# Fused non-local attention, linear attention and expert routing: three score buffers, one value bank and one side bank in PSUM, and sampled scores in four column groups

## What was changed

Three score buffers of two banks each take six of the eight PSUM banks, and scores are issued three tiles ahead. One bank holds the values; ScalarE copies it out (`keep_values`) behind the first exponential of the next block. One bank is left for all units; denominators and output projection become units of the plan, the reciprocal is written beside the denominators in that bank, and a unit waits until the one before it is read. The places of units in the plan are changed, and ScalarE reads its units one tile after their issue instead of two. A sampled score tile, one 128x128 matmul before, is made by four matmuls of 32 queries each, in four column groups.

```diff
+AHEAD = 3
 BATCH, BATCHES = 3, 3
 COLS = HW // 2
-DEN_AT, PROJECT_AT = 4, 11
...
-        recip, y_one = sb("recip", [P, QG]), sb("y_one", [P, QG])
+        y_raw, y_one = sb("y_raw", [P, QG]), sb("y_one", [P, QG])
...
-        s_ps = [ps(f"s_ps{b}", [P, 2, 512]) for b in range(2)]
-        y_ps = [ps(f"y_ps{b}", [P, 512]) for b in range(2)]
-        u_ps = [ps(f"u_ps{b}", [P, 512]) for b in range(2)]
+        s_ps = [ps(f"s_ps{b}", [P, 2, 512]) for b in range(AHEAD)]
+        y_ps, u_ps = ps("y_ps", [P, 512]), ps("u_ps", [P, 512])
...
+        SHIFT_AT = ((7, 9, 19, 24, 26, 29), (70, 72, 74, 78, 80, 86))
         for j in range(2):
             for u, (kind, what) in enumerate(shift_units):
-                plan.append((j * PAIR_TILES + 9 + 32 * u // UNITS, kind, (1 - j, u, what), "v"))
-
-        IN_AT, SUM_AT, CENTRE_AT, SQUARE_AT = (15, 63), (20, 68), (22, 70), (27, 76)
-        VAR_AT, RSTD_AT, NORM_AT, BACK_AT = (34, 83), (39, 88), (42, 93), (46, 98)
+                at = SHIFT_AT[j][u] if sample else SHIFT_AT[j][0] + 28 * u // UNITS
+                plan.append((at, kind, (1 - j, u, what), "v"))
+
+        IN_AT, SUM_AT, CENTRE_AT, SQUARE_AT = (13, 64), (20, 70), (22, 71), (27, 76)
+        VAR_AT, RSTD_AT, NORM_AT = (34, 84), (38, 87), (41, 89)
+        BACK_AT = ((48, 50, 52), (92, 96, 98))
+        DEN_AT, PROJECT_AT = 4, 11
         for r in range(2):
             plan += [(IN_AT[r] + 2 * i, "in", (r, i), "a") for i in range(NT // 3)]
-            plan += [(BACK_AT[r] + 2 * i, "back", (r, i), "a") for i in range(NT // 3)]
-        plan += [(46, "gram", (), "v"), (49, "gram_v", (), "a"), (52, "mix", (), "v")]
-        plan += [(57 + 2 * c, "mixed", (c,), "v") for c in range(NCH)]
-        plan += [(104 + 2 * c, "logits", (c,), "v") for c in range(COLS // 2 // LCH)]
+            plan += [(BACK_AT[r][i], "back", (r, i), "a") for i in range(NT // 3)]
+        plan += [(44, "gram", (), "v"), (46, "gram_v", (), "a"), (54, "mix", (), "v")]
+        plan += [((56, 60, 62)[c], "mixed", (c,), "v") for c in range(NCH)]
+        plan += [(103 + 2 * c, "logits", (c,), "v") for c in range(COLS // 2 // LCH)]
+        plan += [(sbi * KT + DEN_AT, "den", (sbi,), "v") for sbi in range(SBS)]
+        plan += [(sbi * KT + PROJECT_AT, "z", (sbi,), "v") for sbi in (0, NSB + 1, NSB + 2)]
         plan.sort(key=lambda x: x[0])
         L = len(plan)
         L_V = sum(x[3] == "v" for x in plan)
         L_A = L - L_V
-        assert L % 2 == 0 and plan[-1][3] == plan[-2][3] == "v"
-
-        def bank_of(i):
...
         def wait_bank(pe, n, i):
 
-            former = plan[i - 2]
-            seen = reads_before(i - 1, former[3]) if i >= 1 else -1
-            if i < 2:
-                seen = i - 1
-            if former[3] == "v":
-                pe.wait_ge(read_v, n * L_V + (UNITS + seen))
+            if plan[i - 1][3] == "v":
+                pe.wait_ge(read_v, n * L_V + (UNITS + reads_before(i, "v")))
             else:
-                pe.wait_ge(read_a, n * L_A + seen)
+                pe.wait_ge(read_a, n * L_A + reads_before(i, "a"))
...
                 for i, (t, c) in enumerate(parts):
-                    last = nc.tensor.matmul(bank[:, i * KEYS:(i + 1) * KEYS], q[j][0:3 * CI, t * P:(t + 1) * P],
-                                            k[j][0:3 * CI, c * KEYS:(c + 1) * KEYS], start=True, stop=True)
+                    for g in range(4):
+                        last = nc.tensor.matmul(bank[g * CI:(g + 1) * CI, i * KEYS:(i + 1) * KEYS],
+                                                q[j][0:3 * CI, t * P + g * CI:t * P + (g + 1) * CI],
+                                                k[j][0:3 * CI, c * KEYS:(c + 1) * KEYS],
+                                                start=True, stop=True, skip_group_check=True)
...
+            elif kind == "den":
+                last = denominators(pe, n, what[0])
+            elif kind == "z":
+                last = out_project(pe, n, what[0])
...
-                    last = nc.tensor.matmul(s_ps[t % 2][g * CI:(g + 1) * CI, b, 0:HALF],
+                    last = nc.tensor.matmul(s_ps[t % AHEAD][g * CI:(g + 1) * CI, b, 0:HALF],
...
-            for i, part in enumerate(acc):
+            for i, part in enumerate(before(sbi)[2]):
                 for g in range(4):
-                    last = nc.tensor.matmul(bank[g * CI:(g + 1) * CI, QG:2 * QG], ones[:, :], part[:, g * QG:(g + 1) * QG],
+                    last = nc.tensor.matmul(u_ps[g * CI:(g + 1) * CI, 0:QG], ones[:, :], part[:, g * QG:(g + 1) * QG],
                                             start=i == 0, stop=i == BATCHES, skip_group_check=True)
-            last.then_inc(den_done, 1)
+            return last
...
                     pe.wait_ge(exp_done, n * IMG_TILES + (t + 1))
-                    if tp == PAIR_TILES - 2:
+                    if tp == PAIR_TILES - AHEAD:
                         pe.wait_ge(row_in[1 - j], n * 16 + (j + 2) * 16)
-                    scores(j if tp < PAIR_TILES - 2 else 1 - j, (tp + 2) % PAIR_TILES)
+                    scores(j if tp < PAIR_TILES - AHEAD else 1 - j, (tp + AHEAD) % PAIR_TILES)
                     for i, unit in enumerate(plan):
                         if unit[0] == t:
                             if unit[1] == "score" and unit[2][1] == 0:
@@ -514,25 +522,23 @@
                             if unit[1] == "row" and unit[2][1] == len(score_units):
                                 pe.wait_ge(shift_set, n * 2 + (j + 2))
                             wait_bank(pe, n, i)
-                            unit_products(pe, n, unit, bank_of(i))
+                            unit_products(pe, n, unit, u_ps)
 
                     if kt == 0:
-                        pe.wait_ge(y_free, n * SBS + (sbi + 1))
+                        pe.wait_ge(y_copied, n * SBS + (sbi + 1))
                     for g in range(4):
-                        last = nc.tensor.matmul(y_ps[sbi % 2][g * CI:(g + 1) * CI, 0:QG], v[j][:, kt, :],
+                        last = nc.tensor.matmul(y_ps[g * CI:(g + 1) * CI, 0:QG], v[j][:, kt, :],
                                                 probs_of(t)[:, g * QG:(g + 1) * QG],
                                                 start=kt == 0, stop=kt == KT - 1, skip_group_check=True)
                     last.then_inc(pv_done, 1)
...
-                    if kt == DEN_AT:
-                        denominators(pe, n, sbi)
-                    if kt == PROJECT_AT and before(sbi)[0] == 1:
-                        out_project(pe, n, sbi)
...
+        def keep_values(act, n, sbi):
+
+            act.wait_ge(pv_done, n * IMG_TILES + (sbi * KT + RING))
+            act.wait_ge(y_done, n * SBS + (sbi + 1))
+            nc.scalar.activation(y_raw[:, :], y_ps[:, 0:QG], ACT.Copy).then_inc(y_copied, 1)
...
-                                         s_ps[t % 2][:, :, 0:HALF], ACT.Exp).then_inc(exp_done, 1)
+                                         s_ps[t % AHEAD][:, :, 0:HALF], ACT.Exp).then_inc(exp_done, 1)
+                    if t % KT == 0:
+                        keep_values(act, n, t // KT)
                     for i, unit in enumerate(plan):
-                        if unit[0] == t - 2 and unit[3] == "a":
+                        if unit[0] == t - 1 and unit[3] == "a":
...
+        def normalise(dve, n, sbi):
+
+            j, s, _ = before(sbi)
+            den, recip = u_ps[:, 0:QG], u_ps[:, QG:2 * QG]
+            count = n * SBS + (sbi + 1)
+            if worst is not None:
+                dve.wait_ge(worst_done, count)
+                nc.vector.tensor_tensor(worst[:, :], worst[:, :], den, ALU.max).then_inc(worst_done, 1)
+            nc.vector.reciprocal(recip, den).then_inc(recip_done, 1)
+            dve.wait_ge(recip_done, count)
+            dve.wait_ge(y_copied, count)
+            y_out = y_sum[:, s, :] if j == 0 else y_one[:, :]
+            nc.vector.tensor_tensor(y_out, y_raw[:, :], recip, ALU.mult).then_inc(y_done, 1)
+            dve.wait_ge(y_done, count + 1)
+            dve.sem_inc(read_v, 1)
...
+            if j == 1:
+                nc.vector.tensor_tensor(y_sum[:, s, :], y_sum[:, s, :], y_one[:, :], ALU.add).then_inc(y_summed, 1)
...
+        def residual(dve, n, sbi):
+
+            _, s, _ = before(sbi)
+            count = projected(n, sbi) + 1
+            if s == 0:
+                dve.wait_ge(feat_loaded, (n + 1) * 32)
+
+                dve.wait_ge(read_a, n * L_A + upto_a("in", 1))
+                dve.wait_ge(t_saved, n * 16 + 16)
+            nc.vector.scalar_tensor_tensor(t_now[:, s * HALF:(s + 1) * HALF], u_ps[:, 0:2 * QG],
+                                           b_z2[:, 0:1], feat[:, s * HALF:(s + 1) * HALF], ALU.add, ALU.add).then_inc(t_written, 1)
+            dve.wait_ge(t_written, count)
+            dve.sem_inc(read_v, 1)
...
-                    if kt == DEN_AT + 2:
-                        normalise(n, sbi)
-                    if kt == PROJECT_AT + 1 and before(sbi)[0] == 1:
-                        residual(n, sbi)
```

(85 more changed lines are left out.)

## The computation

```python
# x: (16, 64, 48, 48) f32; hw = 2304 positions, CI = 32
q, k, v = proj(x, Wq, bq), proj(x, Wk, bk), proj(x, Wv, bv)      # (16, 2304, 32)
kb, vb = image before's k, v (the first image its own)
ka, va = image after's k, v (the last image its own)
def attend(kk, vv):
    a = softmax(einsum('nqd,nkd->nqk', q, kk))
    return einsum('nqc,dc->nqd', einsum('nqk,nkd->nqd', a, vv), Wz) + bz
x = attend(kb, vb) + attend(ka, va) + x
t = tokens of x                                                   # (16, 2304, 64)
t = t + linear attention of layernorm(t)                          # sum over 8 heads, no softmax
t = t + expert-choice MLP of layernorm(t)                         # 32 experts, 8 tokens each, GELU
```

## Where the time went without the edit

| | |
|---|---|
| time before, median of 3 runs | 2165.64 us (2160.34 to 2168.0) |
| profiled execution: its own time, its span | 2161.14 us, 2159.4 us |
| TensorE matmul, busy | 1926.6 us (89%) |
| VectorE, busy | 1493.2 us (69%) |
| ScalarE, busy | 1543.5 us (71%) |
| GpSimd, busy | 1525.4 us (71%) |
| mean granted TensorE clock | 0.954 |
| 1000.00 to 1118.50 us, busy: TensorE, ScalarE, GpSimd, VectorE | 110.08, 91.69, 95.23, 84.61 us |

### Its profile

The page is one execution under the profiler, slowest core; times in us unless marked ns, Lnnn a source line. Parts: engine busy times, 40 slices in busy tenths (PEclk is TensorE's granted clock), DMA queues, the critical chain, the costliest instruction groups (busy, mean ns, idle before and its releaser), DMA issues. The chain is left out here.

```text
span 2159.4 us, 87147 instructions
## 1 busy us (share of the span) xinstructions
PE 1926.6 (89%) x34968; PEld 1104.9 (51%) x34968; DVE 1493.2 (69%) x1332; ACT 1543.5 (71%) x2243; POOL 1525.4 (71%) x818
## 2 busy tenths in 40 slices
PE   8499999999999999999999999989999999999666
PEld 4255555555555555555555555555555555555343
DVE  5467767676768677676767677767767676768654
ACT  6377777777777777777777777777877777777330
POOL 0077877777888878787778788877877787878210
PEclk9799999999999999999999999999999999999678
DMA  9701111111110111111111110111111111110365
GB/s 263 234 14 35 53 35 53 35 53 35 42 35 32 35 36 53 35 53 35 53 35 42 35 46 22 46 42 35 53 35 53 35 53 36 42 33 33 132 254 177
DMA packets 51121, 132.77 MB, mean 61 GB/s; under 512 B 10827, under 2 KB 11723, under 8 KB 49931
## 3 DMA queue, kind: packets, MB, share of 16 engines
q1 hardware_dynamic: 50459, 125.86, 19.0%
q10 hardware_dynamic: 240, 0.88, 0.1%
HBM read 77.89 MB, written 38.63 MB: 54 GB/s over the span
## 5 line engine op out<-in xcount | busy, mean ns | idle before, releaser
L619 POOL TENSOR_TENSOR sampled_acc_g<-sampled_acc_g,sampled_probs_g 128x768 f32<-128x768 f32 x672 | 1259.5, 1874 | 205.9 <-ACT sampled_probs_g L574 171.0
L768 DVE TENSOR_REDUCE sampled_acc_v<-sampled_probs_v 128x768 f32<-128x2304 f32 x288 | 809.0, 2809 | 274.3 <-PE sampled_y_ps L466 264.7
L445 PE MATMUL sampled_s_ps<-sampled_q,sampled_k 97*32 97x384 f16 x13840 | 900.0, 335 | 78.4 <-ACT sampled_probs_g L574 60.8
L574 ACT ACTIVATE sampled_probs_g<-sampled_s_ps 128x768 f32<-128x768 f32 x864 | 701.3, 812 | 210.7 <-PE sampled_s_ps L445 182.0
L574 ACT ACTIVATE sampled_probs_v<-sampled_s_ps 128x768 f32<-128x768 f32 x864 | 699.5, 810 | 175.9 <-PE sampled_s_ps L445 144.8
L445 PEld LDWEIGHTS sampled_s_ps<-sampled_q,sampled_k 97*32 97x32 f16 x13840 | 320.0, 97 | 403.4 <-ACT sampled_probs_g L574 199.3
L522 PE MATMUL sampled_y_ps<-sampled_probs_g,sampled_v 128*32 128x192 f32 x6912 | 452.2, 335 | 0.0
L522 PE MATMUL sampled_y_ps<-sampled_probs_v,sampled_v 128*32 128x192 f32 x6912 | 451.8, 336 | 0.0
L619 POOL TENSOR_TENSOR sampled_acc_g<-sampled_probs_g 128x768 f32<-128x768 f32 x96 | 175.3, 1826 | 192.4 <-ACT sampled_probs_g L574 192.4
L522 PEld LDWEIGHTS sampled_y_ps<-sampled_probs_g,sampled_v 128*32 128x32 f32 x6912 | 199.2, 112 | 123.6 <-issue 56.8
L522 PEld LDWEIGHTS sampled_y_ps<-sampled_probs_v,sampled_v 128*32 128x32 f32 x6912 | 199.0, 112 | 102.4 <-issue 29.8
(11 more groups left out here) (157 smaller groups left out, 1436.3 us busy)
## 6 DMA issues: line engine op xcount, KB each, us to landing
t_all<-sampled_t_now SPq DMA_DIRECT2D x17, 576.0 KB, 3.3
sampled_q<-qk_hi SPq DMA_DIRECT2D x66, 144.0 KB, 2.7
sampled_k<-qk_hi SPq DMA_DIRECT2D x66, 144.0 KB, 3.2
sampled_v<-v_scr SPq DMA_DIRECT2D x33, 288.0 KB, 3.8
x_in<-in_x SPq DMA_DIRECT2D x32, 288.0 KB, 4.5
sampled_feat<-in_x SPq DMA_DIRECT2D x32, 288.0 KB, 4.3
x_tok_scr<-sampled_x_tok SPq DMA_DIRECT2D x16, 576.0 KB, 4.9
out<-sampled_f_later SPq DMA_DIRECT2D x32, 288.0 KB, 4.3
```

The costliest lines, as they stand in the source:

```text
L445: last = nc.tensor.matmul(s_ps[t % 2][g * CI:(g + 1) * CI, b, 0:HALF], k[j][:, kt * P + g * CI:kt * P + (g + 1) * CI], q[j][:, cols], star ...
L574: nc.scalar.activation(probs_of(t).rearrange("p (b i) -> p b i", b=2), s_ps[t % 2][:, :, 0:HALF], ACT.Exp).then_inc(exp_done, 1)
L619: nc.gpsimd.tensor_tensor(acc[:, :], first, probs_of(t), ALU.add).then_inc(add_g, 2 if kt == 3 else 1)
L768: nc.vector.tensor_reduce(acc_v[done % BATCHES][:, :], probs_v[:, low:low + BATCH, :].rearrange("p r i -> p i r"), AX.X, ALU.add).then_inc ...
```

## A guess before measuring

TensorE was taken to set the attention loop's pace and lose time waiting. Gains of 6 us less 0.5 to 1 gave about 5.3 us an image, 16 times: 84 us of 2165.64, so 2081 us, 2025 to 2135 in 8 of 10 cases.

## On the chip

Change in run time: +15.9%.

The changed kernel takes 2509.34 us (median of 4, 2505.47 to 2511.86) against 2164.87 us: 1.159 times the time before, 95% interval 1.157 to 1.162. That is 344 us more, where 84 us less were forecast. The profiled execution spans 2510.2 us at a mean granted clock of 0.929.

What follows compares the result with a forecast made beforehand.

Steps and rivals of the forecast that it cites:

- TensorE sets the pace in the attention loop and loses time by waiting: Attention loop: score groups 0.65 us apart make 70 of 118.42 us an image; matmuls wait 4.1 us for exponentials, 2.6 for tokens.
- credited with 4 us an image: Third score buffer, attention loop: 1.5 us of the 4.1 us exponential waits, plus an estimated 2.5 us of short waits.
- the short waits of the kernel before: Plain stretches of the attention loop, score groups further apart than 0.65 us: an estimated 2.5 us gained by the third buffer.
- the single side bank gives back 0 to 2 us an image, 0.5 to 1 likeliest: Side bank: VectorE holds it for reciprocal and product, its 2.8 us sums can delay a read; loss 0 to 2 us an image.
- strongest counter-case: Serial bank stalls TensorE 2.8 us twice an image, sixteen-matmul units cost double: 4.3 us an image lost, about 2234 us; slower 0.10.
- Its other half: Sampled-score units in the attention loop: units of sixteen matmuls cost double, 4.7 us more on ten of them.
- normalising the tokens earlier takes 2 us from TensorE's wait for them: Attention loop: normalising earlier, with the transposes behind it later, takes 2 us of the 2.6 us wait for normalised tokens.
- making a sampled score in four column groups is even, within 0.2 us a unit: Sampled-score units, costing 0.47 us each: four times the matmuls, each a quarter as wide, counted even within 0.2 us.
- ScalarE's six copies of the values are off the path: Value bank: ScalarE's six copies are off the path, with no cost put in the sum.

## Looking back

### Why the prediction was wrong

It forecast 2081 us, 84 us faster; the kernel takes 2509 us, 344 us slower.

**The main cause is the single side bank, the one PSUM bank that all units of side work now share, read in order by an engine with work of 2.8 us in between.** With two score buffers the kernel takes 2592 us with one side bank and 2436 us with two: 156 us, 9.8 us an image. This loss of the second bank outweighs the third score buffer, which the same banks bought and which saves 82 us. In the trace of the changed kernel TensorE waits 12.6 us an image for VectorE to read the bank: the denominators hold VectorE for 2.4 us, the sum of 2.79 us that was due comes next, then the read, and only then the next unit.

Undone one after the other, in this order, the parts lead back to the kernel before (in another order their sizes may differ; the two steps of 82.5 and 156.3 are good to about 10 us):

| kernel | us | step |
|---|---|---|
| changed | 2509.3 | |
| two score buffers | 2591.8 | +82.5 |
| and two side banks | 2435.5 | -156.3 |
| and full-width sampled scores, ScalarE reading later | 2348.1 | -87.4 |
| and the old places in the plan | 2243.8 | -104.3 |
| and two value banks, denominators outside the plan: the kernel before | 2165.0 | -78.8 |

Step by step:

- *That TensorE sets the pace in the attention loop and loses time by waiting* was right. The third score buffer was credited with 4 us an image; it is worth 82.5 us, 5.2 us an image, with everything else of the change in place. That the two agree is in part luck: the 4 us were to come from the short waits of the kernel before, and the 5.2 us are measured where the single side bank makes long ones. Alone the third buffer was not tried.
- *That the single side bank gives back 0 to 2 us an image, 0.5 to 1 likeliest,* is the step that failed first. It took the durations from the right rows (the sums of 2.8 us) but did not walk VectorE's order through the plan: which read stands behind which sum, and whether the next unit comes before it. The term was 9.8 us in the runs. The prediction's own strongest counter-case named just this mechanism and priced it at two stalls of 2.8 us an image; there are eleven waits, 12.6 us, more than twice that in sum. Its other half, that a sampled-score unit of sixteen matmuls would cost double, did not happen.
- *That normalising the tokens earlier takes 2 us from TensorE's wait for them* failed in sign. The normalising was moved one tile earlier, to the tile of a sum, and denominators are read just ahead of that sum now; it runs at 1005.36 us behind both, and the Gram unit, moved two tiles earlier, waits 3.9 us, where the longest wait for tokens was 2.6 us. The new places of the units in the plan cost 104 us even with two side banks.
- *That making a sampled score in four column groups is even, within 0.2 us a unit,* was wrong by a cost that is not in the unit. The unit gained (it stretches its tile by 0.23 us for 0.47 us), but alone in the kernel before the column groups cost 36 us (1.017 times, 1.015 to 1.019), and taken out of the changed kernel they give 50 us: one more instruction packet in each pass of the loop, and a second stop of TensorE behind the jump, 2.3 to 3.3 us in the changed kernel, with slower groups behind it. The kernels with and without the column groups differ in this stop in every pass; that it comes from the length of the loop's instructions is argued from the packets and not shown.
- *ScalarE's reading of a unit one tile after its issue instead of two* was in the diff and not in the sum. Put back alone, it gives 50 us: ScalarE stands before a unit that TensorE has not finished, while scores for the next exponential lie ready.
- *That ScalarE's six copies of the values are off the path* is doubtful: with all else undone, the kernel with one value bank and denominators as units is still 79 us slower than before, and in it exponentials wait 5.8 us an image for delayed sums and the copy waits 4.2 us for the value product. The two were not separated.
- Not in the sum either: behind many of the stops TensorE's clock is at its lower level for some groups (0.64 us between starts for 0.33 us). The mean granted clock over eleven images is 0.94, and 0.98 before; as an estimate from these, that costs at most 6 us an image more than before.

The price of the trade was wrong: with the rest of the change in place, the same two banks are worth 82 us as a third score buffer, and the second side bank, which needs only one of them, is worth 156 us.

### What to carry to other kernels

When buffers are taken away from side work, write down for the engine that reads them its instructions in order with their durations, and put each read behind what stands ahead of it: the wait is the longest single instruction there, not the read. Reading an engine's share of busy time as slack (VectorE 69% busy) says nothing on this, since it serves in order. In a long unrolled loop count the instructions that a "free" split adds, and look at what the engine does right after the jump back.

### What the runs showed of the hardware that was not expected

- Behind the jump back of the loop TensorE stops once in the kernel before (2.6 to 3.3 us). With 108 more sampled-score matmuls an image and one more packet on the instruction queue for each pass it stops twice, in every pass of all five such kernels. The second stop is 1.5 to 3.3 us long and for no engine: with three score buffers in the middle of a value product, with two before a group of scores.
- After a wait of 3.9 us eight matmuls take 0.64 us instead of 0.33 us for some microseconds, at a granted clock of 0.84 over the stretch. The length of a stop alone does not tell whether this follows: after a wait of 2.06 us, before the second sampled-score unit at 964.67 us, the groups go on 0.33 us apart, while after one of 1.94 us, at 986.28 us, they are 0.64 us apart from 987.43 us on and the granted clock is 0.51 from 987.30 to 990.70 us.
